# Graph passes without a landing wait in mid-group, with small memsets between the gathers

## The edit

In both passes the wait after the fourth gather goes. A scratch tile of 4 x 32 columns is added, and after every second gather GpSimd clears 32 columns of it. Each memset counts up a semaphore, and waits for the memset of the same columns one group earlier.

```diff
-    names = ["loaded", "onehot", "added"]
+    names = ["loaded", "onehot", "added", "idle"]
...
+        IDLE = sc.sb(f"{tag}_IDLE", [P, HG, 32])
...
             def step_attending(k):
...
                 for u in range(GRP):
                     pool.indirect_dma_start(G[:, r, u, :], None, table, bass.IndirectOffsetOnAxis(
                         ap=IDX[:, k * GRP + u:k * GRP + u + 1].bitcast(U32), axis=0)).then_inc(gather_done[r], 16)
-                    if u == HG - 1:
-                        pool.wait_ge(gather_done[r], (k // RINGS + rounds0) * 16 * GRP + 16 * HG)
+                    if u % 2 == 1:
+                        at_least(pool, s["idle"], (k - 1) * HG + u // 2 + 1)
+                        pool.memset(IDLE[:, u // 2, :], 0.0).then_inc(s["idle"], 1)
...
             def step_placing(g):
...
-                    if u == HG - 1:
-                        pool.wait_ge(gather_done[r], (g // RINGS + rounds0) * 16 * GRP + 16 * HG)
+                    if u % 2 == 1:
+                        at_least(pool, s["idle"], (g - 1) * HG + u // 2 + 1)
+                        pool.memset(IDLE[:, u // 2, :], 0.0).then_inc(s["idle"], 1)
```

## What the kernel has to compute

```python
# layer 0 (attention, 4 heads)
h = (x @ W).reshape(N, H, C)
e = leaky_relu(a_src[src] + a_dst[dst], 0.2)
p = jnp.exp(e - segment_max(e, dst)[dst])
alpha = p / (segment_sum(p, dst)[dst] + 1e-16)
out = segment_sum(alpha[:, :, None] * h[src], dst)
...
# layer 1 (weighted)
messages = edge_val[:, None] * embeddings[edge_src]
neighbor_emb = segment_sum(messages, edge_dst)
```

## Baseline

| | |
|---|---|
| time, median of 3 (us) | 8371.44 (8368.87 to 8371.81) |
| profiled execution: time, span (us) | 8361.48, 8359.7 |
| busy: PE, DVE, ACT, POOL (GpSimd) | 66%, 47%, 19%, 65% |
| first pass: gathers, first and last start (us) | 1664, 190.6 to 2660.8 |
| second pass: gathers, first and last start (us) | 1616, 3988.6 to 6534.3 |
| 400 to 2500 us (first pass): granted TensorE clock, DMA share | 0.81, 0.33 |
| 4600 to 6400 us (second pass): granted TensorE clock, DMA share | 0.71, 0.29 |

### Profiler output for the unedited kernel

The page is one execution under the profiler, slowest core; times in us unless marked ns, Lnnn a source line. Parts: engine busy times, 40 slices in busy tenths (PEclk is TensorE's granted clock), DMA queues, the critical chain, the costliest instruction groups (busy, mean ns, idle before and its releaser), DMA issues. The chain is left out here.

```text
span 8359.7 us, 116142 instructions
## 1 busy us (share of the span) xinstructions
PE 5535.4 (66%) x27644; PEld 4714.2 (56%) x27645; DVE 3936.1 (47%) x10109; ACT 1566.6 (19%) x3440; POOL 5454.7 (65%) x5690
## 2 busy tenths in 40 slices
PE   3777777777775379992455544444444659999993
PEld 3655555555554268982333333333333559999993
DVE  4666666777776620004344444333343543333325
ACT  1122222122211133330000000000000124444431
POOL 3666666666666667777566666666666657777762
PEclk7788888887887589996677777676677859888886
DMA  3333333333333245554333322222222123333598
GB/s 119 90 90 91 91 90 90 89 89 89 89 90 106 64 144 174 171 174 122 94 89 89 90 81 80 80 80 80 80 80 80 27 58 81 78 80 78 76 73 177
DMA packets 426059, 793.32 MB, mean 95 GB/s; under 512 B 129163, under 2 KB 267135, under 8 KB 425685
## 3 DMA queue, kind: packets, MB, share of 16 engines
q0 software_dynamic: 235504, 474.87, 25.1%
q1 hardware_dynamic: 190436, 317.20, 11.4%
HBM read 720.67 MB, written 70.98 MB: 95 GB/s over the span
## 5 line engine op out<-in xcount | busy, mean ns | idle before, releaser
L1153 PE MATMUL g_pM<-g_G,g_S 128*128 x3328 | 1212.6, 542 | 1519.9 <-ACTq L1047 1483.7
L833 POOL DMA_INDIRECT g_G<-table,X x1664 | 1594.8, 958 | 876.5 <-DMA g_G<-table,X 433.2
L843 POOL DMA_INDIRECT g_G<-table,g_IDX x1616 | 1535.0, 950 | 865.1 <-issue 430.4
L1153 PEld LDWEIGHTS g_pM<-g_G,g_S 128*128 128x128 f32 x3328 | 927.1, 286 | 1805.3 <-issue 1602.3
L1121 PE MATMUL g_pM<-g_G,g_S 128*128 128x260 f32 x3328 | 1255.5, 538 | 671.1 <-DVE acc L950 663.1
L1121 PEld LDWEIGHTS g_pM<-g_G,g_S 128*128 128x128 f32 x3328 | 827.4, 265 | 954.8 <-DVE acc L950 767.8
L958 DVE TENSOR_TENSOR acc<-g_pM,acc 128x256 f32 x1664 | 700.1, 421 | 1346.2 <-PE g_pM L1153 1343.6
L618 POOL DMA_INDIRECT slots<-sort_PAIR,sort_ADDR x1024 | 1028.4, 1004 | 429.7 <-issue 294.0
L1696 POOL DMA_INDIRECT q_G<-table,slot x1072 | 1027.7, 959 | 362.9 <-issue 320.9
L950 DVE TENSOR_TENSOR acc<-g_pM,acc 128x260 f32 x1664 | 712.5, 428 | 244.7 <-PE g_pM L1121 89.1
L938 DVE TENSOR_SCALAR g_S<-iota,g_REL,g_WT 128x128 f32<-128x128 f32 x1664 | 596.5, 359 | 194.4 <-issue 172.4
(11 more groups left out here) (334 smaller groups left out, 7072.4 us busy)
## 6 DMA issues: line engine op xcount, KB each, us to landing
e_W<-in_L_ffn_W SPq DMA_DIRECT2D x210, 512.0 KB, 4.6
sort_PAIR<-slot_rows SPq DMA_DIRECT2D x66, 512.0 KB
g_G<-table,X POOLq DMA_INDIRECT x1664
g_G<-table,g_IDX POOLq DMA_INDIRECT x1616
ys_all<-ew_Y SPq DMA_DIRECT2D x196, 128.0 KB, 1.8
sm_Y<-ys_all SPq DMA_DIRECT2D x28, 896.0 KB, 11.0
q_ST<-slot_rows SPq DMA_DIRECT2D x34, 512.0 KB
sort_ADDR<-slot_rows SPq DMA_DIRECT2D x34, 512.0 KB, 4.5
```

The costliest lines, as they stand in the source:

```text
L833: pool.indirect_dma_start(G[:, r, u, :], None, table, bass.IndirectOffsetOnAxis(ap=IDX[:, k * GRP + u:k * GRP + u + 1].bitcast(U32), axis= ...
L843: pool.indirect_dma_start(G[:, r, u, :], None, table, bass.IndirectOffsetOnAxis(ap=IDX[:, g * GRP + u:g * GRP + u + 1].bitcast(U32), axis= ...
L1153: m = pe.matmul(pM[r % 2 * 2 + half][:, u % HG, :], S[:, r, u, :], rows.rearrange("p a d -> p (a d)"), start=True, stop=True)
```

## Expected

The prediction took GpSimd, stopped by its landing waits, to set the pace in both graph passes. It summed 8371 - 725 + 35 + 25 + 33 to about 7740 us, 8 times in 10 between 7650 and 7930.

## On the chip

Faster: a run takes 8.2% less time than it did.

The changed kernel takes 7680.97 us (7673.82 to 7684.25) against 8368.51 us of the kernel before, both medians of eight runs. The ratio is 0.9179, 95% interval 0.9169 to 0.9189: 687.5 us less. The profiled execution spans 7679.5 us.

The account below looks back on a forecast made before the run.

Parts of the forecast that it names:

- 725 us of waiting above the ordinary gap: GpSimd's landing waits in both graph passes: removing them gives back about 1.77 us per group, 371 and 354 us.
- about 35 us to stay behind in the first pass: First pass, where VectorE also does the long scans: an estimated 35 us of the gain is not realised.
- the loop of TensorE's sums and VectorE's one-hot matrices: Second pass: TensorE's sums and VectorE's one-hots form a loop guessed to keep 25 us of the gain.
- 33 us for the memsets: GpSimd in both passes: memsets nearly fit the 0.30 us gap between gathers; 0.02 us allowed for each of 1640.
- The three allowances: Amounts added back against the gain: 35 us first pass, 25 us second pass, 33 us memsets.
- The way to a slower kernel that the prediction named: Gather queue backs up without the wait: 3280 gathers each 0.3 us longer, 984 us, ending near 8630 us; slower 0.06.
- The single gather of 1.83 us that it took as a sign: One unpaced gather took 1.83 us in place of 0.96, suggesting the landing wait had been pacing the queue.

## Afterwards

### Why the prediction was right

**The main cause.** GpSimd issues the gathers and sets the pace of both graph passes, and the wait after a group's fourth gather made it sit out the landing of that gather: 2.08 us in each of 208 groups and 2.05 us in each of 202, where the gap between two gathers is otherwise 0.30 us. Without the wait the two passes were 345.0 and 343.7 us shorter, 688.7 together, as much as the measured gain of 687.5. With the wait put back beside the memsets the ratio to the kernel before was 1.0012. Without wait and without memsets it was 0.9166 (0.9151 to 0.9181), an interval that holds the changed kernel's 0.9179.

The Trainium skill, DMA: Bandwidth & Descriptors, Anatomy of one DMA, gives a fixed cost of about 2.0 us for a DMA that GpSimd issues, and the time of the data on top. The 2.05 to 2.08 us from the end of a gather's record to the next gather's start lie near it; from the start of that record it is about 3.0 us, and no run here shows from where the page's figure counts.

**Point by point.** The prediction reckoned that 725 us of waiting above the ordinary gap go and that nearly all of it lies on the path. That held: 688.7 of 725.

It expected about 35 us to stay behind in the first pass, where VectorE also scans for the sort. Over the whole pass 26 us did (371 less 345.0), so the place was right and the size near. The prediction gives no working for the 35, so that it came out near is in part luck. VectorE runs the long scan in every second group of one stretch. The scans before and after the change (duration min/median/max in ns, first and last start in us):

```profile
L903 DVE TENSOR_TENSOR_SCAN X<-g_pF,g_BASE,X x50: 2342/2343/2346, 1449.5 to 2621.6; 128x1024 f32<-128x1024 f32 x50
```

```profile
L906 DVE TENSOR_TENSOR_SCAN X<-g_pF,g_BASE,X x50: 2343/2343/2346, 1265.8 to 2294.4; 128x1024 f32<-128x1024 f32 x50
```

From the first to the last of the 50 scans a pair of groups took 23.92 us before (49 steps) and 20.99 after: 2.93 us less, where two waits above the gap are 3.56 us. The missing 0.63 us over 50 pairs is 31 us. VectorE, and not GpSimd, holds the pair there. VectorE's waits in that stretch, before and after (us, times, longest):

```profile
DVE g_Z L993 <- DMA g_G<-table,X: 136.7, 49, 3.8
```

```profile
DVE g_Z L996 <- PE g_pM L1124: 24.8, 49, 1.4
```

After the change no wait for landed rows is left there. By the last scan GpSimd had started 1649 gathers, where it had started 1638 before: it ran further ahead, which gave some 11 us back behind the scans. Without the memsets the pair took 21.06 us, and memsets that were 0.19 us longer, 1.5 us in a pair of groups, moved it only to 21.63 us. Ahead of the scans the first pass gave back 185.2 us (1258.9 to 1073.7 us up to the first scan), of 191.8 us of waiting above the gap there.

It guessed 25 us for the loop of TensorE's sums and VectorE's one-hot matrices in the second pass. That was too much: without wait and memsets the second pass was 348.7 us shorter, of 353.6 us of waiting above the gap, so about 5 us stayed behind.

It allowed 33 us for the memsets, 0.02 us each. They cost less: 6 ns each in the second pass, 5 us in all, and nothing that can be seen in the first. The reasoning was right, and a run with memsets of 256 columns confirmed its mechanism: a memset of 0.14 us and the 0.17 us behind it fill the 0.30 us that two gathers leave anyway, while one of 0.33 us cost 0.19 us each time where GpSimd sets the pace, and 269 us in all.

The three allowances were 93 us together, and some 36 us of them appeared (725 less 688.7). That is why 7740 us was forecast and 7681 measured.

The way to a slower kernel that the prediction named, gathers that back up once nothing paces them, did not appear: without wait and memsets their median was 946 ns, as before. The single gather of 1.83 us that it took as a sign ran, in the kernel before, beside an operation of VectorE (L670, 1.96 us from 3835.78 us), so it may have been held up in the way that the last section tells; no run here tests that.

### What to carry to other kernels

Where the engine that issues the transfers sets the pace, a wait on it for a transfer issued just before costs that transfer's latency in every round. Ask instead for something issued several transfers earlier: a wait for the group before, at the same place, cost nothing that can be told apart here (ratio 0.9162 with it, 0.9166 without any). And before an instruction is priced by its duration, look at the gap that it will stand in, and at what the engine that comes next in line does: here VectorE kept 31 us of the gain in the stretch of its scans.

### What the runs showed of the hardware

The gap of 0.30 us between two indirect gathers has room for other work of GpSimd: a memset of 0.14 us goes into it for 6 ns. It is open what fills the gap otherwise; the records do not show it.

A gather that starts during VectorE's predicated copy, which follows each scan, takes longer. VectorE's and GpSimd's timelines of the changed kernel:

```profile
1499.49 1.29 DVE L912 COPY_PREDICATED X<-X 128x1024 f32<-128x1024 int32 x1 [0.15 <-DVE X L906]
...
1520.91 1.37 DVE L912 COPY_PREDICATED X<-X 128x1024 f32<-128x1024 int32 x1 [0.15 <-DVE X L906]
```

```profile
1500.09 1.47 POOL L834 DMA_INDIRECT g_G<-table,X  x1 [0.30 <-issue]
...
1521.92 1.15 POOL L834 DMA_INDIRECT g_G<-table,X  x1 [0.17 <-issue]
```

The gathers take 1.47 and 1.15 us where the median is 0.95, and both end 0.78 to 0.79 us after the copy does (1501.56 after 1500.78, 1523.07 after 1522.28). It is no accident of these two: in the changed kernel 49 gathers beside the 50 copies took 1.09 to 1.89 us, and each ended 0.77 to 0.85 us after its copy, whatever its start. Gathers already under way when the copy began kept their 0.95 us. That reads as the gather standing still until the copy is done. It was there before the change as well: 28 gathers, with the same 0.77 to 0.85 us.

The Trainium skill, GPSIMD Engine Reference, Specifications, says that GpSimd contends for SBUF with VectorE's instructions that have two inputs in SBUF, as this copy has. The traces agree for the copy, but no run here took it away. VectorE's subtraction g_ARG<-g_L, 0.18 us and also with two inputs in SBUF, lengthened no gather that it met.
